# Writing a mask's bias into PSUM with ScalarE ahead of the score products of tiles 3 to 7

## What was changed

For tiles 0 to 2 the bias stays a product of a row of ones with the mask's bias. For tiles 3 to 7 ScalarE copies the bias, repeated for the 16 heads, into both halves of the tile's bank, after the subtraction of tile n - 2, and signals a new semaphore; TensorE waits for it and accumulates all its products onto what is there. On ScalarE each of these copies stands right behind the exponent of tile n - 2.

```diff
@@ scores_half, scores
-                pe.matmul(acc, onerow[:, :], bias[:, b * S:(b + 1) * S].unsqueeze(1).to_broadcast([P, NH // 2, S]),
-                          start=True, stop=False)
+                if n < PRE:
+                    pe.matmul(acc, onerow[:, :], bias[:, b * S:(b + 1) * S].unsqueeze(1).to_broadcast([P, NH // 2, S]),
+                              start=True, stop=False)
...
-                                False, k == KD - 1)
+                                False, k == KD - 1, skip_group_check=n >= PRE)
...
-                wait(pe, sub_ok, n - 1)
+                if n < PRE:
+                    wait(pe, sub_ok, n - 1)
+                else:
+                    pe.wait_ge(pre_ok, n - PRE + 1)
@@ ScalarE
+            def preset(n):
+
+                act.wait_ge(sub_ok, n - 1)
+                b = n // TPB
+                act.copy(scores_ps[n % 2][:, :, :].rearrange("p a (h s) -> p (a h) s", s=S),
+                         bias[:, b * S:(b + 1) * S].bitcast(F32).unsqueeze(1).to_broadcast([P, NH, S])).then_inc(pre_ok, 1)
...
             exponent(1)
+            preset(3)
...
             exponent(2)
+            preset(4)
...
             exponent(3)
+            preset(5)
...
                 exponent(n + 2)
+                if n + 4 < NT:
+                    preset(n + 4)
```

More of the change, by code:

```diff
@@ L35 @@
 RS = 4
+PRE = 3
 SCALE = float(HD) ** -0.5
@@ L219, in build @@
         xn_ok, xt_ps, xt_hi, xt_lo = sem("xn_ok"), sem("xt_ps"), sem("xt_hi"), sem("xt_lo")
+        pre_ok = sem("pre_ok")
         sc_half, mx_half, sub_half, exp_half = sem("sc_half"), sem("mx_half"), sem("sub_half"), sem("exp_half")
```

## The program it belongs to

```python
# x: (4, 256, 256) tokens, ctx: (4, 64, 128), mask: (4, 64) all true, 16 heads of 128, 8 key/value heads
q, k, v = project(layernorm(x), Wq), project(ctx, Wk), project(ctx, Wv)
scores = jnp.einsum('bhtd,bhsd->bhts', q, k) / sqrt(128)
scores = jnp.where(mask, scores, -jnp.inf)
attn = softmax(scores)
x = x + jnp.tanh(g_xattn[0]) * (einsum('bhts,bhsd->bhtd', attn, v) @ Wo)
x = x + jnp.tanh(g_ffn[0]) * moe_ffn(layernorm(x))     # 4 experts, top 2, and a shared one
```

## The kernel as it stood

| | us |
|---|---|
| median of 3 runs | 236.38 (236.17 to 236.53) |
| span of the profiled execution | 235.1 |
| PE busy | 215.9 (92%) |
| DVE busy | 149.6 (64%) |
| ACT busy | 117.7 (50%) |
| POOL busy | 123.2 (52%) |

### Profiler output for the unedited kernel

The page is one execution under the profiler, slowest core; times in us unless marked ns, Lnnn a source line. Parts: engine busy times, 40 slices in busy tenths (PEclk is TensorE's granted clock), DMA queues, the critical chain, the costliest instruction groups (busy, mean ns, idle before and its releaser), DMA issues.

```text
span 235.1 us, 4680 instructions
## 1 busy us (share of the span) xinstructions
PE 215.9 (92%) x1474; PEld 185.7 (79%) x1474; DVE 149.6 (64%) x332; ACT 117.7 (50%) x232; POOL 123.2 (52%) x112
## 2 busy tenths in 40 slices
PE   4989999999999999999795999999999999999930
PEld 3667767788999899998674888898888898888920
DVE  0599879999979889798977793473333343343310
ACT  3576768726955566588224524433345334443220
POOL 2435222364689999889625104655446564463222
PEclk9999999999999999999999999999999999999995
DMA  6764528122132444241015202233332243222322
GB/s 193 243 217 141 164 113 260 56 67 67 41 118 68 156 159 156 91 155 48 0 47 158 89 3 45 49 54 62 52 62 45 45 65 69 47 47 25 42 25 25
DMA packets 12918, 20.98 MB, mean 89 GB/s; under 512 B 2048, under 2 KB 7808, under 8 KB 12896
## 3 DMA queue, kind: packets, MB, share of 16 engines
q1 hardware_dynamic: 9248, 15.71, 20.6%
q0 software_dynamic: 3648, 4.98, 12.9%
HBM read 16.10 MB, written 4.59 MB: 88 GB/s over the span
## 4 chain that ended last, share of the span: by engine, by line
PE 49%; DMA 24%; DVE 10%; issue 7%; ACT 4%; POOL 2%; POOLq 1%; SPq 0%; ACTq 0%; DVEq 0%
DMA out_dram<-probs,tok 20%; PE bankR L364 5%; PE bankQ L244 4%; PE bankS L244 4%; PE bankP L244 4%; PE bankQ L246 4%; PE bankQ L245 4%; PE bankP L246 4%; PE bankP L245 4%; DMA raw<-kvq_dram 3%; PE bankS L246 3%; PE bankS L245 3%; ACT probs L814 3%; PE bankR L411 2%; PE bankP L341 2%
## 5 line engine op out<-in xcount | busy, mean ns | idle before, releaser
L1437 POOL DMA_INDIRECT out_dram<-probs,tok x19 | 30.1, 1582 | 51.4 <-ACT probs L814 44.1
L1419 POOL TENSOR_TENSOR reg<-raw,reg 128x768 fp32r<-128x768 f32 x16 | 30.9, 1938 | 3.6 <-ACT reg L763 3.2
L1428 POOL DMA_INDIRECT probs<-x2d,tok x19 | 20.3, 1068 | 13.6 <-issue 10.8
L244 PE MATMUL bankS<-reg,hT 128*128 x76 | 21.7, 285 | 1.8 <-DVE hT L1220 1.8
L814 ACT ACTIVATE probs<-bankS,wgt_tab 128x256 f32<-128x256 f32 x14 | 6.6, 474 | 32.6 <-DMA out_dram<-probs,tok 27.5
L1220 DVE TENSOR_TENSOR hT<-bankR,hT 128x512 fp32r<-128x512 f32 x19 | 13.1, 691 | 15.2 <-ACT hT L798 15.1
L1387 POOL TENSOR_TENSOR w_lo<-raw,w_hi 128x512 fp32r<-128x512 f32 x8 | 10.4, 1301 | 23.0 <-ACT w_hi L687 23.0
L245 PE MATMUL bankS<-reg,hT 128*128 x76 | 21.6, 285 | 0.0
L246 PE MATMUL bankS<-reg,hT 128*128 x76 | 21.5, 283 | 0.0
L1211 DVE TENSOR_TENSOR gT_lo<-bankS,gT_hi 128x256 fp32r<-128x256 f32 x19 | 8.0, 423 | 20.6 <-ACT gT_hi L784 20.6
L1400 POOL TENSOR_TENSOR probs<-probs,rcp 128x1024 f32<-128x1024 f32 x8 | 15.2, 1906 | 4.8 <-DVE rcp L1002 4.6
(11 more groups left out here) (265 smaller groups left out, 674.6 us busy)
## 6 DMA issues: line engine op xcount, KB each, us to landing
raw<-ffn_dram SPq DMA_DIRECT2D x18, 384.0 KB, 3.2
raw<-kvq_dram SPq DMA_DIRECT2D x6, 384.0 KB, 3.3
probs<-wo_dram SPq DMA_DIRECT2D x8, 256.0 KB, 3.1
x_sb<-x_dram SPq DMA_DIRECT2D x1, 1024.0 KB, 6.2
x2d<-xn SPq DMA_DIRECT2D x8, 128.0 KB, 1.7
out_dram<-x_sb SPq DMA_DIRECT2D x8, 128.0 KB
raw<-kvq_dram SPq DMA_DIRECT2D x2, 256.0 KB, 3.7
probs<-x2d,tok POOLq DMA_INDIRECT x19, 2.9
```

Of the source, the lines that this page charges most:

```text
L244: eng.matmul(acc, l_hi, r_hi, start=start, stop=False, **kw)
L1419: pool.tensor_tensor(lo, raw[:, (m + 2) % RS, :], hi.bitcast(F32), ALU.subtract).then_inc(wf_lo, 1)
L1428: pool.indirect_dma_start(out=x_blk[:, i % 4, :], out_offset=None, in_=x2d[:, :], in_offset=bass.IndirectOffsetOnAxis(ap=tok[:, i:i + 1], ...
L1437: pool.indirect_dma_start(out=out[:, :], out_offset=bass.IndirectOffsetOnAxis(ap=tok[:, i:i + 1], axis=0), in_=y_blk[:, i % 4, :], in_offs ...
```

## Forecast, written ahead of the run

The prediction took TensorE, gapless from about 54 to 91 us, as the bound, with GpSimd close to full. Terms +1.0 - 0.46, +1.3 - 0.46, -1.4 and GpSimd's 0.4 to 0.5 gave about 0.5 us slower: 236.9 us, range 235.6 to 238.0.

## Measured

New time over old: 1.0106, so slower.

The changed kernel took 239.48 us (median of 4 runs, 238.47 to 240.3) against 236.28 us (236.17 to 236.53). The ratio is 1.0106, 95% interval 1.0074 to 1.0138: slower by 1.7 to 3.3 us. A second measurement, on a chip where the kernel before itself spread from 236.08 to 239.76 us, gave 239.22 us against 237.14, ratio 1.0085 (1.0054 to 1.0115). All ratios leave out the few executions in the chip's slower state, so they need not equal the quotient of the medians, which hold all executions. The profiled execution of the change has a span of 237.9 us against 235.1.

What follows compares the result with a forecast made beforehand.

Steps and rivals of the forecast that it cites:

- Slower, with TensorE's 2.3 us of savings used up: Whole kernel: ten bias products save 2.3 us at most, waits outweigh them, about 0.5 us slower; slower by over 0.2%: 0.43.
- TensorE bounds the stretch: From about 54 to 91 us TensorE runs without gaps; each half-tile's bias product holds it 0.23 us.
- TensorE waits for the first write, 0.55 us net: Tile 3's scores: TensorE waits some 1.0 us for ScalarE's write ending near 54.95, saves 0.46, so 0.55 later.
- The second write delays ScalarE's weight split, and GpSimd starts 1.5 us late: Tile 4's write precedes ScalarE's split of weight tile 2; GpSimd, idle until 61.05, starts some 1.5 us later (0.55 + 0.97).
- TensorE waits once more, 1.3 us, at the first turn of the second norm, for ScalarE: GpSimd's late scale releases ScalarE late, so TensorE waits at the turn from 68.88, about 1.4 us behind at 70.3.
- GpSimd's small gaps close, and its probabilities of tile 7 come at most 0.5 us late: GpSimd, close to full until about 94 us, catches up slowly; tile 7's probabilities up to 0.5 us later, routing waits.
- TensorE returns to its old time at 92 us: Scores of tiles 5, 6 and 7 save 0.46 us each, 1.4 us together, bringing TensorE back at 92 us.
- the sum: Whole kernel: +1.0 - 0.46, +1.3 - 0.46 for tile 4, -1.4, and 0.4 to 0.5 from GpSimd: about 0.5 us slower.
- the last term: GpSimd's part at the end of the stretch, its late probabilities of tile 7: 0.4 to 0.5 us slower.

## Afterwards

### Why the prediction was wrong

The main cause of the measured outcome: most of the stretch from 54 to 107 us is paced not by TensorE but by a row of work through ScalarE, VectorE and GpSimd, and two of the five writes stand on ScalarE at the head of that row. They delay it by 1.8 us, 1.5 of which is still there at its end and 1.1 at ScalarE's last eviction. With only the writes of tiles 3 and 4 the kernel took 1.0083 (1.0025 to 1.014) of the time before; with only those of tiles 5, 6 and 7 it took 0.9983 (0.9948 to 1.0018). Leaving the ten bias products out and putting nothing in their place gave 0.9997 (0.996 to 1.0035). This explains 1.1 to 1.5 of the 2.5 and 2.0 us that the two measurements gave; the rest stays open.

The traces are compared over one stretch, from ScalarE's exponent of tile 1 to GpSimd's split of weight tile 14: 51.95 us before, 53.45 in both traces of the change.

- *Slower, with TensorE's 2.3 us of savings used up.* The direction was right. The forecast time was 236.9 us with a range to 238.0, and the kernel took 239.48.
- *TensorE bounds the stretch.* It is busy without gaps before, and the chain of waits runs along it up to 91.5 us, but for most of the stretch it does not set the pace. Its turns of the second norm come 7.63 us apart while the other three engines go round in 6.90, so it falls behind, and only at 91.55 us does VectorE wait for it, for some 0.25 us. With all ten products gone the stretch fell from 51.95 to 51.33 us, 0.62 of 2.3: 0.37 of tile 3's saving, whose scores come before GpSimd's first split, and 0.24 at that one wait. The turn with it takes 7.12 to 7.16 us in the three traces that keep the bias products of tiles 5 to 7, and 6.91 in the five that do not. The Trainium skill (Perfetto Trace Analysis, Identifying the Most-Contended Engine) says that TensorE's matmul busy share is not a good measure of how close a kernel is to roofline, the limit that arithmetic and memory set. This case gives no reason to trust it more: 92% busy, and a quarter of the removed work came back.
- *TensorE waits for the first write, 0.55 us net.* It waited 1.07 us as forecast (1.0), but it also lost 0.24 us of overlap between the turns and its first product, and the net delay was 0.84. The term was sized 0.3 us too small.
- *The second write delays ScalarE's weight split, and GpSimd starts 1.5 us late.* Right in kind; it was 1.79 us. Two copies of nearly the same length on ScalarE alone, with TensorE untouched, lengthened the stretch by 0.95 us, the length of the second one; the first fell into a wait of 1.76 us.
- *TensorE waits once more, 1.3 us, at the first turn of the second norm, for ScalarE.* The size was right, 1.28 us, and the place and the releaser were not: it waited at 67.34 us, ahead of that turn, for VectorE's addition of the attention. The turn came 1.77 us late instead of 1.4. That VectorE's row is late too was no part of the forecast.
- *GpSimd's small gaps close, and its probabilities of tile 7 come at most 0.5 us late.* This is the step that failed: the term of 0.4 to 0.5 us measured 1.50. Of the 1.79 us at GpSimd's first split only 0.29 was won back in 35 us, and 0.24 of that at the one turn where VectorE had waited for TensorE. The waits in GpSimd's row were counted as slack. They are part of a ring: its scale releases ScalarE's norm and splits, those VectorE's addition, subtraction, splits and statistics, and those its next scale, 6.90 us per turn before and after. A delay of the whole ring moves the waits along with the work. It also is no matter of GpSimd's start alone: with the weight split moved ahead on ScalarE, GpSimd began 3.7 us earlier than in the change and then waited 1.97 and 1.21 us for VectorE, and the stretch was still 1.15 us longer than before. The page's slices of 8 and 9 tenths, said to last until 94 us, in fact last until 112.
- *TensorE returns to its old time at 92 us.* Its turn there came 0.58 us late from the same mark. That it was nearly back hardly mattered, as the others waited for it there no longer.
- *What was not in the sum.* With 1.50 us in place of the last term the sum would give 237.9 us, inside the range and still 1.6 short of 239.48. The effect of the change at ScalarE's last eviction is 1.12 us in one trace and 1.15 in another; the measured ratios stand for 2.5 (1.7 to 3.3) and 2.0 (1.3 to 2.7) us. The first profiled pair differs by 2.8: 0.53 us arose before the change acts, and not again in the second trace, and 1.15 came in the scatters at the end. In the four traces with the writes of tiles 3 and 4 the time from the last eviction to the end is 9.12 to 10.29 us and the slowest scatter took 4.7 to 5.4 us to land; in the four without it is 7.97 to 8.34 us, and 4.0 to 4.4. That is a hint, from eight executions, and nothing in the runs gives it a mechanism; what part of it the change causes stays open.

### What to carry to other kernels

A gapless engine at the head of the chain of waits is not yet the bound. Compare the time that it takes per tile with that of the engines around it: here TensorE took 7.63 us and the others 6.90, so it fell behind, but the stretch was nearly over before anyone had to wait for it. Ask at which tile others first wait for it; of the work taken off TensorE, only that ahead of the ring's start and that felt at this one wait brought time. Work moved to an engine with idle time costs what it delays at the place where it stands in the queue: a copy of 1 us was free where that engine waited 1.76 us anyway, and cost its full length one tile later. And a wait inside a ring of several engines is no slack for the ring; count what is won back only from engines that wait for something outside it.

### What the runs showed of the hardware

- TensorE's wait of 1.07 us cost 0.24 us beyond itself, at a granted clock of 1.00 in the whole stretch (the level of 2.4 GHz), before the wait and after it. The first product after the wait took 0.47 us; before, the product in its place took 0.48 but started 0.24 us ahead of the end of the turns before it. What the wait costs on top is this overlap, and not clock.
- ScalarE's copy of 128x1024 took 1.01 us into PSUM and 1.03 us, as bytes, into SBUF, and the next instruction started 0.94 us after the copy's start in both. The Trainium skill (ScalarE: Activation LUTs, What ACT_TABLE_LOAD costs) gives 186 ns plus 0.833 ns per element for an ACTIVATE with immediate scale and bias, 1.04 us for 1024 as an estimate. The traces of these two copies agree to 0.03 us.
- Scatters of 128 rows landed in 3.7 to 5.4 us within one execution (with the writes of tiles 3 and 4 alone). A late one shifts those that follow: two in a row then stood up to 6.2 us apart instead of 4.86, and the last eviction to the end took 10.29 us there against 7.97 in the kernel before.
